# Moving the second gelu from step 34 to step 46 of the loop, with a buffer of their own for the gates

**Trace summary.** How to read it: one execution, slowest core, us unless ns; L and a number is a source line. 1 busy time by engine, 2 the same in 40 slices (tenths; PEclk the granted TensorE clock), 3 DMA queues, 4 the chain that set the end, 5 groups by cost and what they waited for, 6 DMA issues and landing times.

```text
span 1458.6 us, 25803 instructions
## 1 busy us (share of the span) xinstructions
PE 1381.7 (95%) x7623; PEld 712.8 (49%) x7623; DVE 1100.8 (75%) x1918; ACT 1006.5 (69%) x1702; POOL 491.6 (34%) x636
## 2 busy tenths in 40 slices
PE   7999999999999999999999999999999999999977
PEld 4444444444545454444545444454544445454467
DVE  4867778687877868797886869788687977857374
ACT  0556678777787877777786767778677777866743
POOL 2111323343442334344232334423243442322233
PEclk9999999999999999999999999999999999999999
DMA  6030312112031211203021120302112031210000
GB/s 139 13 59 17 56 20 43 31 39 35 12 63 19 51 29 37 36 11 61 17 52 28 37 36 11 61 17 53 28 37 37 10 61 19 45 30 20 12 0 23
DMA packets 54487, 51.26 MB, mean 35 GB/s; under 512 B 10264, under 2 KB 36376, under 8 KB 54424
## 3 DMA queue, kind: packets, MB, share of 16 engines
q1 hardware_dynamic: 54432, 50.57, 18.3%
HBM read 11.68 MB, written 4.19 MB: 11 GB/s over the span
## 4 chain that ended last, share of the span: by engine, by line
PE 62%; DVE 20%; ACT 7%; issue 7%; SPq 2%; DMA 1%; DVEq 1%; POOL 0%; ACTq 0%; POOLq 0%
PE fill_ps L488 25%; PE o_ps L642 12%; PE sT_ps L610 11%; DVE maxes L1163 9%; PE s_ps L629 3%; PE fill_ps L448 3%; DVE gated L1136 2%; PE fill_ps L504 2%; DVE o_chan L1043 2%; ACT acts L838 2%; ACT probs L925 2%; PE fill_ps L525 2%; PE sT_ps L488 2%; DVE gated L1129 2%; ACT L925 1%
## 5 line engine op out<-in xcount | busy, mean ns | idle before, releaser
L1163 DVE TENSOR_REDUCE maxes<-s_ps 128x2 f32<-128x1024 f32 x506 | 615.1, 1216 | 258.5 <-PE s_ps L629 257.6
L925 ACT ACTIVATE probs<-sT_ps 128x512 f32<-128x512 f32 x1024 | 556.7, 598 | 287.3 <-PE sT_ps L610 285.3
L610 PE MATMUL sT_ps<-q_rows,k_rows 26*128 26x512 f32 x1024 | 276.1, 496 | 9.7 <-ACT probs L925 8.0
L642 PE MATMUL o_ps<-probs,v_cols 128*16 128x512 f32 x2048 | 272.9, 606 | 1.7 <-ACT o_group L833 1.7
L610 PEld LDWEIGHTS sT_ps<-q_rows,k_rows 26*128 26x128 f32 x1024 | 103.1, 182 | 331.2 <-issue 190.8
L629 PE MATMUL s_ps<-k_rows,q_rows 24*128 24x512 f32 x1012 | 253.2, 496 | 10.9 <-DVE maxes L1163 8.6
L488 PE MATMUL fill_ps<-hid_a,h1T 128*128 128x512 f32 x720 | 214.7, 424 | 18.2 <-DVE hid_a L1050 13.2
L488 PE MATMUL fill_ps<-hid_a,h2T 128*128 128x512 f32 x708 | 211.7, 415 | 0.3 <-POOL hid_a L1393 0.3
L488 PEld LDWEIGHTS fill_ps<-hid_a,h1T 128*128 128x128 f32 x720 | 123.8, 190 | 78.8 <-issue 47.8
L1393 POOL TENSOR_TENSOR hid_a<-acts,hid_a 128x512 fp32r<-128x512 f32 x32 | 45.9, 1454 | 282.1 <-DVE hid_a L1050 259.6
L488 PEld LDWEIGHTS fill_ps<-hid_a,h2T 128*128 128x128 f32 x708 | 120.8, 188 | 39.7 <-issue 21.3
(11 more groups left out here) (207 smaller groups left out, 1756.0 us busy)
## 6 DMA issues: line engine op xcount, KB each, us to landing
q_rows<-q_split SPq DMA_DIRECT2D x256, 48.0 KB
k_rows<-k_split SPq DMA_DIRECT2D x256, 48.0 KB
o_chan<-o_group SPq DMA_DIRECT2D x256, 32.0 KB
x_in<-in_L_attn_x SPq DMA_DIRECT2D x16, 256.0 KB, 2.8
x_res<-in_L_attn_x SPq DMA_DIRECT2D x16, 256.0 KB, 3.2
out_x<-y_out SPq DMA_DIRECT2D x15, 256.0 KB, 3.2
q_rows<-max_rows SPq DMA_DIRECT2D x128, 8.0 KB
gated<-in_L_ffn_h_w SPq DMA_DIRECT2D x1, 1024.0 KB, 8.4
```

What stands on the lines that cost most here:

```text
L610: nc.tensor.matmul(sT_ps[:, sT_bank(u), :], k_rows[strip, g, P * kt:P * kt + P], q_rows[strip, g, :], start=True, stop=True).then_inc(sT_d ...
L642: last = nc.tensor.matmul(o_ps[32 * i:32 * i + 2 * D, :], v_cols[:, kt, 4 * g + i, :], probs[:, t % 2, i, :], start=(kt == 0), stop=(kt == 3))
L925: nc.scalar.activation(probs[:, t % 2, i, :], sT_ps[:, sT_bank(u), :], ACT.Exp, scale=SCALE).then_inc(exp_done, 1)
L1163: nc.vector.reduce_max(maxes[:, g % 2, qt, i:i + 2], banks, AX.X).then_inc(max_done, 1)
```

**Old kernel.**

| | before |
|---|---|
| time, median of 3 runs | 1460.5 us |
| the profiled execution's own time | 1460.39 us |
| its span in the profile | 1458.6 us |
| TensorE busy (PE) | 1381.7 us, 95% |
| VectorE busy (DVE) | 1100.8 us, 75% |
| ScalarE busy (ACT) | 1006.5 us, 69% |
| GpSimd busy (POOL) | 491.6 us, 34% |

**Task.**

```python
x = x + layernorm(attention(layernorm(x)))          # softmax(q k^T / sqrt(8)) v, then a projection
# feed-forward: (B*N) x 128 -> 512 -> 512 -> 512 -> 128, ternary weights with a scale for each output
h = silu((y @ w1.T) * s1) * ((y @ w2.T) * s2)       # gate and up
h = gelu((h @ h1.T) * sh1, exact)                   # first gelu
h = gelu((h @ h2.T) * sh2, exact)                   # second gelu
x = x + layernorm((h @ w3.T) * s3)
```

**Modification.** The second gelu (of h2, entry b-2) is issued by ScalarE at step 46 and no longer at step 34. The gates get the tile gates (a name for z_acts, so far used only after the loop), and pre keeps the h2 values until step 46. The six unused products at step 34 go. ScalarE's two casts acts to hid_b at steps 44 and 46 become one at step 54, and one on VectorE at step 57. The first layer's second block goes to bank 1 and has all its twelve products in steps 48 and 49, with none in steps 50 and 51; the third and fourth have steps 52 to 57 and 58 to 63. ScalarE empties the four blocks at steps 49, 51, 57 and 63 (before 47, 51, 59 and 63). GpSimd's second parts of hid_b come after its deviation of the next input.

```diff
--- before.py
+++ after.py
@@ -33,13 +33,13 @@
      ("h2_1", -2, "act", 0), ("q", 1, "act", 1), ("proj", -1, "act", 1), ("projT", -1, "act", 1), ("h2_2", -2, "act", 0),
      ("k", 1, "act", 1), ("max2", 0, "act", 1), ("h2_3", -2, "act", 0), ("x2T", -1, "act", 0), ("v", 1, "dve", 1)]
     + [(f"{n}{o}", -1, e, bank) for o in range(HC) for n, e, bank in (("gate", "act", 1), ("up", "dve", 0))]
-    + [("max3", 0, "act", 1), ("h1_0", -1, "act", 0), ("h1_1", -1, "act", 0), ("max0", 1, "act", 1),
-       ("h1_2", -1, "act", 0), ("h1_3", -1, "act", 0)]
+    + [("max3", 0, "act", 1), ("h1_0", -1, "act", 0), ("h1_1", -1, "act", 1), ("h1_2", -1, "act", 0),
+       ("max0", 1, "act", 1), ("h1_3", -1, "act", 0)]
 )
 
 H1_LAST = [(0, 44, 6), (1, 50, 6), (2, 56, 8)]
 H2_STEPS = [(0, 4, 4), (1, 8, 4), (2, 12, 8), (3, 20, 10)]
-H1_STEPS = [(0, 44, 4), (1, 48, 4), (2, 52, 8), (3, 60, 4)]
+H1_STEPS = [(0, 44, 4), (1, 48, 2), (2, 52, 6), (3, 58, 6)]
 
 MAX_TURNED = {10: 1, 26: 2, 43: 3, 58: 4}
 ORDER = [f[0] for f in FILLS]
@@ -260,6 +260,7 @@
         tail_done = {(e, part): sem(f"tail_{e}_{part}") for e in ("pe", "act", "dve", "pool") for part in ("a", "w", "z0", "z1")}
 
         z_acts = sb("z_acts", [P, HC, N])
+        gates = z_acts
         z_mid = sb("z_mid", [P, NT, C])
         z_pre = probs[:, 0, :, :]
         z_gated = probs[:, 1, :, :]
@@ -549,8 +550,6 @@
                 if u == 32 and valid(b - 1):
                     wait(pe, normed[LN_MID], 4 * b)
                     turn(b, "x2T", lambda k: mid_norm[:, k, :])
-                if u == 34 and valid(b - 1):
-                    stay_busy(b, "up0", 6)
                 if 35 <= u < 43 and valid(b - 1):
                     o = (u - 35) // 2
                     name, w = (("up", w2T), ("gate", w1T))[u % 2]
@@ -571,7 +570,7 @@
                         pe.wait_ge(hid_lo_pool, 5 * (b - 1) + 3)
                         pe.wait_ge(hid_lo_dve, 3 * (b - 1) + 1)
                     hidden(b, "h1", h1T, hid_a, H1_LAST, u)
-                elif u >= 44 and valid(b - 1):
+                elif u >= 44 and u not in (50, 51) and valid(b - 1):
                     if u < 47:
                         wait(pe, hid_hi_done, 6 * (b - 1) + u - 42)
                     if u == 46:
@@ -889,28 +888,25 @@
                 if u == 32 and valid(b - 1):
                     wait(act, k_split_done, min(b + 2, B) if isinstance(b, int) else b + 2)
                     empty(b, "x2T", turned[:])
-                if u == 34 and valid(b - 2):
-
+                if u in (35, 37, 39, 41) and valid(b - 1):
+                    o = (u - 35) // 2
+                    empty(b, f"gate{o}", gates[:, o, :], scale=s1[:, o:o + 1])
+                if u == 46 and valid(b - 2):
                     gelu(fill_count(b, "h2_3", "act"))
-                if u in (34, 37, 39, 41) and valid(b - 1):
-                    o = (u - 34) // 2
-                    if u == 34 and valid(b - 2):
-                        wait(act, gelu_done, 4 * (b - 1))
-                    empty(b, f"gate{o}", pre[:, o, :], scale=s1[:, o:o + 1])
                 if u in (37, 39, 41, 43) and valid(b - 1):
 
                     o = (u - 37) // 2
                     act.wait_ge(emptied["act"], fill_count(b, f"gate{o}", "act"))
                     act.wait_ge(emptied["dve"], fill_count(b, f"up{o}", "dve"))
-                    nc.scalar.activation(pre[:, o, :], pre[:, o, :], ACT.Tanh, scale=0.5).then_inc(tanh_done, 1)
-                if u in (44, 46) and valid(b - 2):
-                    half = (u - 44) // 2
-                    wait(act, gelu_done, 4 * (b - 2) + 3 + half)
-                    nc.scalar.activation(hid_b[:, 0, 2 * half:2 * half + 2, :], acts[:, 2 * half:2 * half + 2, :],
-                                         ACT.Identity).then_inc(last_hi_done, 1)
-                steps = (49, 55, 63) if isinstance(b, int) and b == LAST else (47, 51, 59, 63)
+                    nc.scalar.activation(gates[:, o, :], gates[:, o, :], ACT.Tanh, scale=0.5).then_inc(tanh_done, 1)
+                if u == 54 and valid(b - 2):
+                    wait(act, gelu_done, 4 * (b - 2) + 3)
+                    nc.scalar.activation(hid_b[:, 0, 0:2, :], acts[:, 0:2, :], ACT.Identity).then_inc(last_hi_done, 1)
+                steps = (49, 55, 63) if isinstance(b, int) and b == LAST else (49, 51, 57, 63)
                 if u in steps and valid(b - 1):
                     o = steps.index(u)
+                    if o == 0 and valid(b - 2):
+                        wait(act, gelu_done, 4 * (b - 1))
                     empty(b, f"h1_{o}", pre[:, o, :], scale=sh1[:, o:o + 1])
 
             def body(b):
@@ -1127,13 +1123,13 @@
                     dve.wait_ge(fill_done, fill_count(b, f"up{o}"))
                     dve.wait_ge(emptied["act"], fill_count(b, f"gate{o}", "act"))
                     nc.vector.scalar_tensor_tensor(out=gated[:, o, :], in0=fill_ps[:, bank_of(f"up{o}"), :], scalar=s2_half[:, o:o + 1],
-                                                   in1=pre[:, o, :], op0=ALU.mult, op1=ALU.mult).then_inc(emptied["dve"], 1)
+                                                   in1=gates[:, o, :], op0=ALU.mult, op1=ALU.mult).then_inc(emptied["dve"], 1)
                 if valid(b - 1) and 38 <= u <= 44 and u % 2 == 0:
 
                     o = (u - 38) // 2
                     wait(dve, tanh_done, 4 * (b - 1) + o + 1)
                     wait(dve, emptied["dve"], fill_count(b, f"up{o}", "dve"))
-                    nc.vector.scalar_tensor_tensor(out=gated[:, o, :], in0=pre[:, o, :], scalar=1.0, in1=gated[:, o, :], op0=ALU.add,
+                    nc.vector.scalar_tensor_tensor(out=gated[:, o, :], in0=gates[:, o, :], scalar=1.0, in1=gated[:, o, :], op0=ALU.add,
                                                    op1=ALU.mult).then_inc(silu_done, 1)
                 if valid(b - 1) and 39 <= u <= 45 and u % 2:
                     o = (u - 39) // 2
@@ -1147,6 +1143,9 @@
                     take_stats(LN_IN, x_in, range(2 * u - 96, 2 * u - 94))
                 if u == 50 and valid(b + 2):
                     aggregate(LN_IN, b + 2)
+                if u == 57 and valid(b - 2):
+                    wait_apart(dve, (gelu_done, 4 * (b - 1)), (last_hi_done, 2 * (b - 2) + 1))
+                    nc.vector.tensor_copy(hid_b[:, 0, 2:4, :], acts[:, 2:4, :]).then_inc(last_hi_done, 1)
                 if u in (56, 57) and valid(b + 2):
                     normalise(LN_IN, b + 2, x_in, x_in, range(2 * u - 112, 2 * u - 110))
             def tokens_of_bank(name):
@@ -1444,12 +1443,12 @@
                         pool.wait_ge(hid_hi_done, 6 * (b - 1) + o + 1)
                         split_hidden(hid_a, gated, slice(o, o + 1)).then_inc(hid_lo_pool, 1)
                 place_v(b + 1, 1)
+                if valid(b + 2):
+                    inverse_deviation(LN_IN, b + 2)
                 if valid(b - 2):
                     for half in (0, 1):
                         pool.wait_ge(last_hi_done, 2 * (b - 2) + half + 1)
                         split_hidden(hid_b, acts, slice(2 * half, 2 * half + 2)).then_inc(last_lo_done, 1)
-                if valid(b + 2):
-                    inverse_deviation(LN_IN, b + 2)
                 place_v(b + 1, 2)
 
             inverse_deviation(LN_IN, 0)
```

**Predicted.** TensorE, 95% busy, paces the loop, with ScalarE's gelu holding steps 34 to 46; 0.8 us gained less 0.1 to 0.3 us, put at 0.6 to 0.7 us in 14 to 15 iterations, gave 1451 us (1438 to 1464, 8 in 10).

**Effect.** Run time went up by 3.3%.

The changed kernel took 1510.6 us (median of 4 runs, 1504.7 to 1512.9) where the kernel before took 1462.5 us in the same comparison: ratio 1.0327, 95% interval 1.0304 to 1.0350. It is slower by 48 us. The profiled execution took 1508.89 us, with a span of 1507.1 us.

The account below looks back on a forecast made before the run.

Parts of the forecast that it names:

- ScalarE's backlog: After the gelu at step 46, with ScalarE's cast at step 54: may cost 0.1 to 0.3 us an iteration.
- Leaving out the six unused products frees nothing by itself: Step 34: the first gate product waits anyway until VectorE has emptied the value bank, at 917.83.
- the scores' wait of 1.0 us: Steps 34 to 46: scores wait for exponentials behind ScalarE's gelu; without it 1.0 us goes, some 0.8 us arriving at step 46.
- The products of steps 46 to 49 cover the gelu's 4.6 us: Steps 46 to 49: product groups of 2.6 us and about 3.4 us cover the moved gelu with its table loads.
- The clock stays up while TensorE idles 1.7 us: Step 34, in the dummies' place: clock expected to hold, as it stayed 1.00 where TensorE was busy 2.93 of 4.00 us.
- The way to slower that it named: Gate stage: clock falls after the idle 1.7 us, 2 us longer in 14 iterations, about 1480 us; slower by over 1%: 0.11.
- the sum: Whole iteration: net gain of 0.6 to 0.7 us in each of 14 to 15 iterations, about 9 us.

**Why the prediction was wrong.**

The main cause of the 48 us is the order of two VectorE instructions at step 57. The prediction did not have it: for all that comes behind step 49 it allowed 0.1 to 0.3 us, for ScalarE's backlog, and put VectorE's new cast and the GpSimd work that it releases at nothing, without a reason. This is the step that failed. The change put a cast there (acts to hid_b) ahead of the normalise of x_in. The cast releases a GpSimd instruction of 2.4 us that works on hid_b in SBUF, and the normalise behind it is then held until that is done: its 64 instructions took 46.0 us in all for 17.7 before. The next maximum comes late, and TensorE's score product waits 1.65 us in each of 12 iterations. With the unused TensorE products of step 34 put back, the changed kernel took 1506.7 us (ratio to the kernel before 1.0303); with these and the normalise ahead of the cast it took 1461.2 us where the kernel before took 1461.3 (ratio 1.0002). These two kernels differ in that order alone: 45 us. About 25 us of it are the wait and what follows from it (2.1 us in each of 12 iterations, seen where the clock is full). The other 20 us or so are left by subtraction and go with the time at the low clock, 102 us before the swap and 38 us after it. That the same order costs as much without the unused products, as in the changed kernel itself, is likely from its equal traces (46.0 and 45.9 us for the normalise) but was not measured: the swap was run with the products only.

Point by point:

- Leaving out the six unused products frees nothing by itself: right. The first gate product still waited for VectorE's copy of the values, with 1.56 us of idle time in the products' place.
- Without the gelu at step 34 the scores' wait of 1.0 us goes, and 0.8 us of it arrives at step 46: this step failed too. The exponential of step 36 did come 1.8 us sooner (47.5 us into the iteration, 49.3 before), but nothing of that was left at step 38. ScalarE reached its copy to o_group sooner and then idled 1.81 us for the transfers out of that tile. The exponential of step 38 came 52.0 us into the iteration, 51.9 before. From the issue of those transfers to ScalarE's copy it was 4.5 us in both kernels (918.61 to 923.14 before, 691.29 to 695.83 after). From this we infer that before, too, the transfers ended just when the gelu's delay did; the profile named only ScalarE, as its copy then had no idle time ahead of it. With two o_group tiles in turn, on top of the unused products and the normalise ahead of the cast, the exponential came at 50.1 us, and the kernel took 1445.7 us, 1.1% less than the kernel before. So a gain of the kind that the prediction hoped for (9 us) exists, 15.4 us, once that second wait is gone too; what two tiles alone would give the kernel before was not measured.
- The products of steps 46 to 49 cover the gelu's 4.6 us: right. Step 48 comes 1.5 us later than before, but by step 52 both kernels are level, at 70.8 us.
- ScalarE's later backlog costs 0.1 to 0.3 us: the size fits. With the order swapped, step 60 comes 0.7 us later than before, and a clean iteration takes 84.7 us for 84.6. But this was the only term for the later steps, and the held VectorE, 2.1 us, was missing from it.
- The clock stays up while TensorE idles 1.7 us: failed. In the changed kernel it fell behind step 34 in ten of the twelve iterations from the third to the fourteenth. The prediction leaned on one stretch of the kernel before, at step 46 of the eleventh iteration, in which TensorE was busy 2.93 of 4.00 us at clock 1.00. The clock stayed up behind it too. The same stretch of the tenth iteration was just as busy, and behind it the clock did fall; a second look would have shown it (windows of the kernel before):

```profile
845.90:849.90 4.00, 2.93 (x12) 1.59 (x12) 3.76 (x7) 4.00 (x7) 3.13 (x5) 1.00 0.31 47
849.00:852.00 3.00, 2.66 (x10) 1.58 (x14) 2.03 (x3) 1.33 (x3) 3.00 (x3) 0.64 0.37 51
```

- The way to slower that it named, the clock after the unused products at a price of 2 us in each of 14 iterations, is real, but its size depends on what else is in the kernel. Taken out of the kernel before alone, the products cost 6.7 us (ratio 1.0060). In the changed kernel their share could not be told from nothing (1.0303 with them, 1.0327 without, intervals overlapping). With the normalise moved four steps earlier, ahead of the cast, they were worth 17.6 us (1.0195 with them, 1.0288 without). The swap without the products was not run.
- Two smaller slips: the loop repeats every 84.5 us and not every 88, and 0.8 us less 0.1 to 0.3 us is 0.5 to 0.7 us an iteration, where the sum has 0.6 to 0.7. Neither matters beside the 2.1 us.

Of the moved work the prediction names only ScalarE's cast at step 54. GpSimd's busy time did not change (491.6 and 491.7 us). What changed was which VectorE instructions its hid_b work runs beside: maxima and statistics before, which were not held, and the normalise after.

**What to carry to other kernels.**

When work of GpSimd on SBUF is moved, list the VectorE instructions that will start inside it and look in the trace for what such instructions do there. Here the maxima from PSUM and the statistics of x_in ran on, while a normalise (tensor_scalar on SBUF) and a scalar_tensor_tensor with two SBUF inputs waited to its end, however small they were. Then try the order in which a VectorE instruction that releases GpSimd comes behind those that it would hold: here that order took nothing away and gave 45 us. A VectorE group whose mean rises with its shape unchanged is the sign to look for. When a wait is taken off the path, ask what the engine would have waited for next, and when that ended. Before counting on the clock to hold through a gap, look at the same step in several iterations.

**What the runs showed of the hardware.**

- A 128x16 scalar_tensor_tensor of 0.17 us took 2.33 us when it started 0.08 us after a GpSimd tensor_tensor of 2.39 us. A tensor_reduce from PSUM took its usual 1.23 us inside such an instruction.
- Four batch-norm statistics with one SBUF input took 0.86 us together inside GpSimd's hid_b instructions, no more than elsewhere (mean 0.28 us each).
- The same gap at the same step does not always bring the clock down. Before the change step 46 was followed by the low clock in only four of the thirteen iterations from the third on, the tenth, twelfth, fourteenth and fifteenth. In the changed kernel two of the iterations from the third to the fourteenth had no fall at all (86.8 us) where others had two falls (88.5 us) or three (91.5 us). The Trainium skill's page TensorE: Matmul & The Clock Gate, section "What's actually happening", says the clock gate has two states, 1.2 and 2.4 GHz; the granted 0.50 and 1.00 here agree.
- The price of one fall of the clock depends on where it comes. Without the unused products, the kernel before took 85.0 us for an iteration with one fall behind step 34; with them it took 86.1 us for an iteration with one fall behind step 46; and 84.5 us with no fall. So the same fall costs 0.5 us in one place and 1.6 us in the other. What takes up the rest behind step 34 is not shown.
